# Transformer block with experts on one core: the second biases as one weighted product, the experts' steps written out, and their opening moved into self-attention's drain

**Trace summary.** The page is one execution under the profiler, slowest core; times in us unless marked ns, Lnnn a source line. Parts: engine busy times, 40 slices in busy tenths (PEclk is TensorE's granted clock), DMA queues, the critical chain, the costliest instruction groups (busy, mean ns, idle before and its releaser), DMA issues.

```text
span 1391.7 us, 45724 instructions
## 1 busy us (share of the span) xinstructions
PE 1292.1 (93%) x15671; PEld 976.8 (70%) x15671; DVE 1167.6 (84%) x3416; ACT 1114.4 (80%) x1886; POOL 712.9 (51%) x557
## 2 busy tenths in 40 slices
PE   5898999999997699986999999999999999999998
PEld 3676778778776588843767667777777777777776
DVE  4799988999998689887999988788878887889885
ACT  3598999999996657655898978888888888888886
POOL 7276777777776865531444433333333333333333
PEclk9899999999998679997999999999999999999999
DMA  5875766766763288800000000000000000000000
GB/s 157 231 211 161 188 187 181 191 185 186 195 172 90 42 216 219 220 14 1 2 1 0 0 1 1 0 0 0 0 0 0 0 0 0 2 8 15 8 17 16
DMA packets 196207, 108.54 MB, mean 78 GB/s; under 512 B 89740, under 2 KB 194028, under 8 KB 196076
## 3 DMA queue, kind: packets, MB, share of 16 engines
q1 hardware_dynamic: 122032, 84.65, 21.9%
q10 hardware_dynamic: 74044, 22.17, 7.2%
HBM read 67.62 MB, written 39.03 MB: 77 GB/s over the span
## 4 chain that ended last, share of the span: by engine, by line
PE 46%; DVE 3%; issue 2%; ACT 1%; DVEq 0%; ACTq 0%
PE pair L1787 22%; PE pair L1769 20%; PE pair L1776 2%; PE pair L1808 1%; PE pair L1799 1%; DVE hs L1693 1%; ACT gf L1614 0%; DVE w1p L1046 0%; DVE gl L1679 0%; DVE w2p L1050 0%; DVE rw L38 0%; DVE st L1640 0%; DVE xl L1740 0%; ACT gh L1619 0%; DVE rs L53 0%
## 5 line engine op out<-in xcount | busy, mean ns | idle before, releaser
L1601 POOL TENSOR_TENSOR gl<-gf,gh 128x1024 f16<-128x1024 f32 x128 | 286.5, 2239 | 480.4 <-ACT gh L1619 480.4
L1614 ACT ACTIVATE gf<-pair,b1c 128x512 f32<-128x512 f32 x512 | 327.2, 680 | 98.3 <-PE pair L1769 97.0
L1787 PE MATMUL pair<-w2p,gh 128*128 (+1 forms) x4096 | 357.3, 219 | 0.0
L1787 PE MATMUL pair<-w2p,gl 128*128 (+1 forms) x2048 | 349.6, 219 | 0.0
L1769 PE MATMUL pair<-xh,w1p 128*128 128x512 f16 x1024 | 329.2, 383 | 9.8 <-ACT gf L1614 8.2
L1787 PEld LDWEIGHTS pair<-w2p,gh 128*128 128x128 f16 x4096 | 319.7, 98 | 23.0 <-issue 0.4
L405 POOL TENSOR_TENSOR pl<-p,ph 128x1024 f16<-128x1024 f32 x128 | 273.1, 2134 | 118.5 <-ACT ph L462 118.4
L1619 ACT ACTIVATE gh<-gf 128x1024 f16<-128x1024 f32 x256 | 270.6, 1057 | 24.0
L1679 DVE SCALAR_TENSOR_TENSOR gl<-gf,gh 128x1024 f16<-128x1024 f32 x128 | 160.8, 1256 | 83.5 <-ACT gh L1619 81.3
L1787 PEld LDWEIGHTS pair<-w2p,gl 128*128 128x128 f16 x2048 | 200.3, 98 | 0.0
L1769 PE MATMUL pair<-xl,w1p 128*128 128x512 f16 x512 | 196.1, 383 | 0.0
(11 more groups left out here) (240 smaller groups left out, 2448.8 us busy)
## 6 DMA issues: line engine op xcount, KB each, us to landing
KS<-k_parts_dram SPq DMA_DIRECT2D x64, 384.0 KB, 4.4
k_parts_dram<-kh SPq DMA_DIRECT2D x64, 256.0 KB, 3.4
cx<-in_ctx_dram ACTq DMA_DIRECT2D x30, 512.0 KB, 4.5
k_parts_dram<-kl SPq DMA_DIRECT2D x64, 128.0 KB, 3.6
w1p<-in_L_ffn_w_dram SPq DMA_DIRECT2D x8, 512.0 KB, 5.8
w2p<-in_L_ffn_w_dram SPq DMA_DIRECT2D x8, 512.0 KB, 7.6
QS<-q_parts_dram ACTq DMA_DIRECT2D x128, 24.0 KB
K<-k_parts_dram SPq DMA_DIRECT2D x8, 384.0 KB
```

The lines of the kernel that those rows point to most:

```text
L1601: pool.tensor_tensor(gl[u.m2][:, 0:h, :], gf[u.m2][:, 0:h, :], gh[u.m2][:, 0:h, :], ALU.subtract).then_inc(d_loP, 1)
L1614: act.activation(gf[u.m2][:, c, :], hb[c][:, :], ACT.Gelu, scale=1.0 / WS, bias=b1c[:, u.step.expert(u.e), c]).then_inc(d_g, 1)
L1787: last = pe.matmul(yb[v.m2][:, t * D:(t + 1) * D], g[:, c, t * P:(t + 1) * P], w2p[:, le, part, c, :].rearrange("p a h -> p (a h)"), start ...
```

**Starting point.**

| | us |
|---|---|
| median of 3 runs (1393.76 to 1394.69) | 1394.58 |
| the profiled execution's own time | 1394.39 |
| its span in the profile | 1391.7 |
| TensorE (PE) busy | 1292.1 (93%) |
| VectorE (DVE) busy | 1167.6 (84%) |
| ScalarE (ACT) busy | 1114.4 (80%) |
| GpSimd (POOL) busy | 712.9 (51%) |

**Computes.**

```python
def _moe_layer(x, rw, rb, g, b, w1, b1, w2, b2):
    logits = jnp.einsum('bsh,he->bse', x, rw) + rb
    probs = jax.nn.softmax(logits, axis=-1)
    vals, idx = jax.lax.top_k(probs, K)
    vals = vals / vals.sum(axis=-1, keepdims=True)
    mu = x.mean(axis=-1, keepdims=True)
    xc = x - mu
    xhat = xc * jax.lax.rsqrt((xc * xc).mean(axis=-1, keepdims=True) + EPS)
    xe = xhat[None] * g[:, None, None, :] + b[:, None, None, :]
    h = jax.nn.gelu(jnp.einsum('ebsh,ehf->ebsf', xe, w1) + b1[:, None, None, :], approximate=False)
    y = jnp.einsum('ebsf,efh->ebsh', h, w2) + b2[:, None, None, :]
    expert_out = x[None] + y
    comb = jnp.einsum('bsk,bske->bse', vals, jax.nn.one_hot(idx, E, dtype=x.dtype))
    return jnp.einsum('bse,ebsh->bsh', comb, expert_out)
...
x = x + _L0_xattn_ref(_layernorm(x, axis=-1), ctx_1024, ctx_1024, mask_Bx1x1xS2_if1, ...)
x = x + _L0_attn_ref(_layernorm(x, axis=-1), L0_attn_W_qkv, L0_attn_b_qkv, L0_attn_W_out, L0_attn_b_out)
x = x + _L0_ffn_ref(_layernorm(x, axis=-1), L0_ffn_router_w, ...)
```

**Change tried.**

- The second biases. The product with `pick` at the head of each unit's outputs is gone, and the first product of the bank starts its sum. In its place, once a step, VectorE writes the step's four routing weights per token as float16 parts (`c16`), TensorE transposes them, ScalarE copies them (`cT16`), TensorE multiplies them with `b2R`, which holds all four biases of the layer placed on matching rows, and VectorE adds the product to the step's four tiles at once. `b2R` is built in self-attention with four products.
- The steps. All 32 are written out; there are no loops left in the experts' stage.
- The opening. The statistics and normalisation of the first four tiles, the moments of the first eight, the rest of the attended rows' statistics and the transposition of the first step are done at the end of self-attention. The low parts of layer 0's expert weights 2 and 3 (of 0 to 3) are made in step 0 instead of in self-attention, the high part of expert 3 at the head of the experts' stage, and the last 16 attended tiles in steps 1 and 2. A GELU of one column (`warm`) runs in the drain, and the first tanh comes after the first unit's GELUs.
- The split of later weights comes after units 2 and 3 of a step, not 0 and 2.

```diff
-        pick = sb(whole, "pick", [P, LE, P], F16)
+        b2R = sb(whole, "b2R", [P, L, 4 * D], F16)
...
+        warm = sb(whole, "warm", [P, 1], F32)
+        xc = sb(whole, "xc", [P, 4, D], F32)
+        d_acc, d_hs = sem("d_acc"), sem("d_hs")
+        d_ln, d_x, d_xT = sem("d_ln"), sem("d_x"), sem("d_xT")
...
                             if at in ((6, 3), (7, 0)):
-                                act.wait_ge(e_gain, 1)
+                                act.wait_ge(e_cols, 3)
                                 act.wait_ge(e_w, WLOAD)
                                 high_weights(act, (6, 7).index(at[0]))
-                            if at == (NBLK, 1):
-                                act.wait_ge(c_s, HEAD + 4)
-                                act.wait_ge(e_ln, HEAD + RSTD_STEPS + 1)
-                                for t in range(FIRST_HS):
-                                    attended(act, t)
-                            if at in ((NBLK, 1), (NBLK, 2)):
-                                high_weights(act, 1 + w)
-                            if at == (NBLK, 3):
-                                act.wait_ge(e_b1, LE)
-                                act.activation(b1r[:, :], bank[1][0:LE, 0:F], ACT.Copy).then_inc(e_cols, 1)
                             if f and w == 0:
                                 act.wait_ge(c_xT, f.n + 1)
...
+                            if at in ((6, 1), (6, 2)):
+                                act.wait_ge(e_T, 3)
+                                act.wait_ge(e_pick, 5)
+                                for t in (2 * w - 2, 2 * w - 1):
+                                    own = slice(32 * t, 32 * t + 32)
+                                    act.activation(b2R[own, :, t * D:(t + 1) * D], bank[0][own, :].rearrange("p (l d) -> p l d", l=L), ACT.Copy)
+                            if at == (7, 3):
+                                act.wait_ge(c_s, HEAD + 4)
+                                act.wait_ge(e_ln, HEAD + RSTD_STEPS + 1)
+                                for t in range(8):
+                                    attended(act, t)
+                            if at == (NBLK, 0):
+                                act.activation(warm[:, :], gain[:, 0:1], ACT.Gelu)
+                                high_weights(act, 2)
+                            if at == (NBLK, 1):
+                                for t in range(8, 12):
+                                    attended(act, t)
+                            if at == (NBLK, 2):
+                                act.wait_ge(e_b1, LE)
+                                act.activation(b1r[:, :], bank[1][0:LE, 0:F], ACT.Copy).then_inc(e_cols, 1)
...
-                            if at in ((7, 3), (NBLK, 1), (NBLK, 2), (NBLK, 3)):
-                                le = w % 4 if at[0] == NBLK else 0
-                                dve.wait_ge(e_b1, le + 1)
-                                low_weights(dve, le)
...
+                            if at == (NBLK, 0):
+
+                                dve.wait_ge(d_hs, 8)
+                                for k in range(8):
+                                    dve.bn_stats(st8[:, k, :], hs[:, k, :]).then_inc(d_ln, 1)
+                                dve.wait_ge(d_ln, 8)
+                                for k in range(8):
+                                    dve.bn_aggr(mv8[:, k // 4, k % 4, :], st8[:, k, :]).then_inc(d_ln, 1)
+                            if at == (NBLK, 1):
+                                flat = lambda r: r[:, :, :].rearrange("p i k -> p (i k)")
+                                dve.wait_ge(d_ln, 16)
+                                inverse_deviation(dve, seed, flat(rs8), flat(rw8), flat(rt8),
+                                                  mv8[:, :, :, 1].rearrange("p i k -> p (i k)"), d_ln, 16)
+                                for k in range(4):
+                                    dve.tensor_scalar(xc[:, k, :], hs[:, k, :], mv8[:, 0, k, 0:1], rs8[:, 0, k:k + 1],
+                                                      ALU.subtract, ALU.mult).then_inc(d_x, 1)
+                            if at in ((7, 3), (NBLK, 1)):
+                                le = (7, NBLK).index(at[0])
+                                dve.wait_ge(e_b1, le + 1)
+                                low_weights(dve, le)
+                    def attended_late():
+                        b = slice(HEAD, NT)
+                        done = HEAD + RSTD_STEPS + 1
+                        for t in range(HEAD, NT):
+                            dve.bn_aggr(mv3[:, t, :], st2[:, t, :]).then_inc(e_ln, 1)
+                        dve.wait_ge(e_ln, done + NT - HEAD)
+                        inverse_deviation(dve, seed, rs3[:, b], rw3[:, b], rt3[:, b], mv3[:, b, 1], e_ln, done + NT - HEAD)
+                        dve.scalar_tensor_tensor(nb3[:, b], mv3[:, b, 0], -1.0, rs3[:, b], ALU.mult, ALU.mult).then_inc(e_ln, 1)
+
                     blocks(step, prepare)(dve)
-                    dve.wait_ge(e_T, 2)
+                    dve.wait_ge(c_st, 2 * NT)
+                    attended_late()
+                    dve.wait_ge(e_T, 4)
                     dve.tensor_tensor(b1c[:, :, :].rearrange("p x c -> p c x"),
                                       bank[0][:, 0:FC * LE].rearrange("p (c x) -> p c x", c=FC),
                                       cols[:, 64:64 + LE * FC].rearrange("p (x c) -> p c x", c=FC), ALU.add)
+
...
+                            if at == (6, 0):
+                                pe.wait_ge(c_vn, NBLK)
+                                pe.wait_ge(e_pick, 5)
+                                pe.wait_ge(e_b2, 3)
+                                for l in range(L):
+                                    last = pe.matmul(bank[0][:, l * D:(l + 1) * D], place[:, l, :, :, :].rearrange("p t g e -> p (t g e)"),
+                                                     b2p[:, :], start=True, stop=True)
+                                last.then_inc(e_T, 1)
...
-                    pe.wait_ge(e_cols, 4)
+                    pe.wait_ge(d_x, 4)
+                    pe.wait_ge(c_oc, NT)
+                    for k in range(4):
+                        last = pe.transpose(bank[6][:, k * P:(k + 1) * P], xc[:, k, :], ident[:, :])
+                    last.then_inc(d_xT, 1)
+                    pe.wait_ge(e_cols, 5)
...
                 run(0, -1, False, attend=False)
                 run(0, 0, False)
-                with eng.Fori(0, SPLITS // 2) as it:
-                    for k in range(2):
-                        run(it, 1 + k, False, splits=True)
+                for s in range(1, 1 + SPLITS):
+                    run(0, s, False, splits=True)
                 if ready:
                     ready()
-                with eng.Fori(SPLITS // 2, LAST // 2 - 1) as it:
-                    for k in range(2):
-                        run(it, 1 + k, False)
-                with eng.Fori(LAST // 2 - 1, NSTEP // 2 - 2) as it:
-                    for k in range(2):
-                        run(it, 1 + k, True)
-                run(0, NSTEP - 3, True)
+                for s in range(1 + SPLITS, NSTEP - 2):
+                    run(0, s, s >= LAST - 1)
                 run(0, NSTEP - 2, True, moments=False)
...
+                        if u and e == 2:
+                            act.wait_ge(d_tc, u.step.n + 1)
+                            wait(act, d_P, u.step.n)
+                            act.activation(cT16[:, :], lbk[:, 64:128].bitcast(F16), ACT.Copy).then_inc(d_cc, 1)
...
-                        if f and e == 3:
-                            act.wait_ge(d_r, RSTEPS * (f.n + 1))
+                        if f and e == 1 and not u:
+                            high_weights(act, 3)
+                            for t in range(12, 16):
+                                attended(act, t)
+                        at = (u.step.n, e) if u and isinstance(u.step.n, int) else None
+                        if at in LATER:
+                            if LATER[at][0] == HEAD:
+                                act.wait_ge(e_ln, HEAD + RSTD_STEPS + 1 + NT - HEAD + RSTD_STEPS + 1)
+                            for t in range(*LATER[at]):
+                                attended(act, t)
+                        weighed = u.step if at == (0, 0) else f if u and f and e == 3 else None
+                        if weighed:
+                            act.wait_ge(d_r, RSTEPS * (weighed.n + 1))
                             act.activation(th[:, :, :], z[:, :, :], ACT.Tanh).then_inc(d_th, 1)
-                    for t in range(FIRST_HS, HEAD):
-                        attended(act, t)
+                    LATER = {(1, 1): (16, 20), (1, 3): (20, 24), (2, 1): (24, 28), (2, 3): (28, NT)}
                     steps(act, unit, high_weights)
 
...
-                        dve.wait_ge(d_acc, 4 * E * f.n + 4 * E)
+                        if isinstance(f.n, int) and f.n < NBLK:
+                            dve.wait_ge(d_hs, 4 * f.n + 4)
+                        else:
```

(129 more changed lines are left out.)

79 lines of the change are left out of this document (31 added, 48 removed).

**Estimate beforehand.** TensorE was taken as the limit in the experts' stage; 9 us (middle steps) + 1 (other steps) + 3 (loop ends) + 11 (opening) = 24 us, so 1394.6 - 24 = 1370 us, range 1360 to 1380.

**Effect.** Faster: a run takes 0.91% less time than it did.

The changed kernel takes 1381.78 us (median of 4 runs, 1380.24 to 1382.62), the kernel before 1394.17 us beside it. The ratio is 0.9909, with a 95% interval of 0.9897 to 0.9922: 12.4 us faster, where 24 us were forecast and at least 14.6 us allowed for. The profiled execution has a span of 1378.5 us.

A forecast was written before the change was run, and what follows sets the result against it.

The forecast's parts named there:

- The opening: Self-attention ends 4 to 5 us later, first GELU starts about 12 us earlier, 1 us lost in first steps: 11 us.
- The middle steps: Some 17 experts' steps where VectorE has room (80.40 of 100 us): about 9 us gained from TensorE's lighter bias work.
- four bias products less one: Each experts' step: TensorE's work falls by some 0.5 us, 16 us in all, about 9 us gained in middle steps.
- loop ends: Experts' loops written out: 3 us gained, since middle windows lack 0.65 us of 100 and the written-out end 0.01.
- The steps that the forecast took as even: First steps and last eight, VectorE with next to no room (94.42, 89.94 of 100 us): almost no gain.
- The last seven steps: Within the forecast's last eight, where final sums are added and VectorE is at 89.94 of 100 us: almost no gain.
- The strongest way to slower: VectorE becomes the limit in every experts' step, each of 32 growing by 1 us: 1416 us; chance of slower 0.05.

**Why the prediction was wrong.**

The direction held and the time fell outside the range: 1381.8 us against 1370 us. The main cause of what was measured: the opening gained 13.6 us net and the 16 middle steps 14.6 us, but steps 0 to 6 lost 12.8 us and the last seven 2.2 us, where the forecast had put almost nothing, because TensorE waits there for VectorE's larger and later work; 7.3 us of it is one wait. By luck the opening and the middle together gave 4 us more than forecast, 28.2 instead of 24 us, so the miss is 12 us and not 16. Taken step by step:

- The opening. The forecast was that the first GELU would move ahead of the routing and the tanh and that self-attention would end 4 to 5 us later, 12 us net. The mechanism was right. The first GELU starts at 632.13 us, as forecast, and the wait of 8.15 us for it is gone. The time from the first bias to the first transposition in step 0 fell from 27.0 to 9.4 us in the changed kernel, and it was 9.0 to 10.1 us in each of the five kernels run with the new opening, against 26.7 us in the one with the old; the drain grew from 21.3 to 25.2 us. Net 13.6 us. Two kernels that both have written-out steps and one bias product per unit, and differ in the opening and the place of the weight splits alone, spend 47.9 us (old) and 34.7 us (new) from self-attention's last scores to the first transposition, and took 1390.9 and 1385.2 us.
- The middle steps. The forecast was 12 us: 9 from four bias products less one, 3 from loop ends. From step 7 to step 23 the gain was 14.6 us. With the loops of the kernel before written out and nothing else changed, that stretch fell by 7.7 us (23.16 to 22.69 us a step); with the biases put back per unit in the changed kernel it rose by 7.2 us (22.27 to 22.70). So the biases were priced about rightly and the loops too low, at 3 us, and in the wrong place. The 0.65 us of 100 that the windows of the kernel before lack is idle time of 0.16 us ahead of the router's products in every step, not at the loop ends: both steps of a loop's pair take 23.15 to 23.17 us.
- The steps that the forecast took as even, with 1 us of loss in the first ones. This is the step that failed. It held that VectorE has next to no room in the first and last steps, and then counted "almost no gain" where the sign was a loss. Two things were missing:
  - The wait for the split weights. In the changed kernel TensorE stands 7.3 us at the head of step 7 for the last split, whose low part had been moved behind unit 3 of step 6; that step took 32.4 us, 6.9 more than before. With the wait alone moved to step 8 the step took 23.5 us and the kernel 1374.9 us. The forecast read the diff's move of the split without asking who waits for its last piece; the wait in that place was in the trace of the kernel before, where TensorE's list of waits from 640 us on has `PE pair L1769 <- DVE w2p L1050: 1.7, 1, 1.7`. This is most of the miss of 11.8 us: 8.2 us in the trace, 5 to 7 us in the times.
  - VectorE's and ScalarE's moved work. From step 0 to step 6 the changed kernel loses 6.0 us against the kernel before. Spreading ScalarE's rows over four steps instead of two gave 1.6 us back; moving three weight parts back into the drain gave 0.6 us there and cost 2.4 in the drain; putting the biases back per unit gave 1.2 us. The rest is open; 4.1 us of waiting in step 0, for the first routing weights' parts and for VectorE's output, were read from the timeline and not tried.
- The last seven steps. A loss of 2.2 us instead of a small gain. TensorE waits about 0.7 us in most of these steps for xl, the low half of the next input, behind VectorE's longer queue, which takes back what the fewer products give. With the biases per unit, VectorE is freed of the addition and two conversions, those waits are gone and the seven steps take 158.9 instead of 161.9 us. Of the loss, 1.6 us stand in a single step of 24.6 us, where a VectorE subtraction ran beside GpSimd's (below); in another kernel with the same code there it took 23.0 us.
- The strongest way to slower, VectorE as the limit of every step, came true only there and in the early steps: in the 16 middle ones TensorE stayed at 99.90 to 99.99 us of 100, with VectorE at 92. The room that the forecast read from the kernel before, VectorE at 80.40 us of 100, did not carry over: with only the loops written out, and no work added, it was 91.18.

So the weighted product, the change's first part, takes four products from TensorE in each step and is worth 7.2 us in the middle, but hands back 3.0 us at the end, 1.2 at the start and 1.8 in the wait at step 7; about 2 us remain in the trace. With the biases back per unit the changed kernel took 1385.2 us, 3.5 us more.

**What to carry to other kernels.**

When work moves from the limiting engine to another, price each stage by the other engine's room there: where it has none, count a loss, not zero. Its busy share is not its room: a part of it can be time in which it is held up. When an instruction that feeds a one-time wait is moved, ask when its last piece is now done and who stands at that wait, and put such a wait where the data are first used: here one line was worth 5 to 7 us, more than the bias change. And measure a stage between marks that both kernels have, because a longer stage and a shorter one can cancel in the total.

**What the runs showed of the hardware.**

A small VectorE operation can take ten times as long while GpSimd runs. In the kernel after, in step 0, the two engines' timeline has

```profile
639.85 2.17 POOL L1649 TENSOR_TENSOR gl<-gf,gh 128x1024 f16<-128x1024 f32 x1 [2.46 <-ACT gh L1671]
639.87 0.17 DVE L1784 TENSOR_SCALAR sel<-sel 128x16 f32<-128x16 f32 x1
...
640.07 1.99 DVE L1787 SCALAR_TENSOR_TENSOR comb<-th,sel 128x16 f32<-128x16 f32 x1
```

The combination of 16 elements, 0.18 us elsewhere, ended at 642.06 us, when GpSimd's subtraction ended (642.02), and one operation of the moments (4 elements, 0.16 us elsewhere) took 2.01 us in the same way, from 651.76 to 653.77 us, beside GpSimd's subtraction from 651.62 to 653.75 us. The Trainium skill, SBUF — State Buffer, "Who interferes with whom", says that a VectorE instruction with two SBUF inputs contends with a GpSimd instruction that reads SBUF, and that the order of issue decides which of the two blocks. The trace agrees for these two, where GpSimd started first.

The same instructions in one of the last seven steps meet in both orders. In the kernel after, the step of 24.6 us:

```profile
1272.23 2.13 POOL L1649 TENSOR_TENSOR gl<-gf,gh 128x1024 f16<-128x1024 f32 x1 [3.12 <-ACT gh L1671]
1272.36 3.09 DVE L1731 SCALAR_TENSOR_TENSOR gl<-gf,gh 128x1024 f16<-128x1024 f32 x1
```

and in the kernel that has three weight parts back in the drain and TensorE's wait at step 8, with the same code there, a step of 23.0 us:

```profile
1267.39 1.22 DVE L1733 SCALAR_TENSOR_TENSOR gl<-gf,gh 128x1024 f16<-128x1024 f32 x1
1267.49 3.12 POOL L1652 TENSOR_TENSOR gl<-gf,gh 128x1024 f16<-128x1024 f32 x1 [3.33 <-ACT gh L1674]
```

About 0.1 us between the two starts decides whether VectorE or GpSimd is the one that is long, and the step differs by 1.6 us.

Such a stall falls on whichever small operation meets it, so VectorE's room in a step depends on the meeting, and its busy share of 92 us in 100 contains such stalls. The last operation of the routing from 850 to 950 us (count, busy us, mean ns), in the kernel before and in the one with only its loops written out:

```profile
L1729 DVE SCALAR_TENSOR_TENSOR z<-top,lg 128x16 f32<-128x16 f32 x5 | 0.9, 174 | 0.2
...
L1723 DVE SCALAR_TENSOR_TENSOR z<-top,lg 128x16 f32<-128x16 f32 x4 | 8.0, 1992 | 0.1
```

Each of the four long ones ended 0.03 to 0.04 us after a GpSimd subtraction that had started about 0.2 us before it.

The loops of the kernel before cost TensorE 0.47 us in each middle step. In each, its queue does two register operations for the router's products, which begin 6.25 us after the transposition instead of 5.92 us with the steps written out, where these operations are absent. That the operations are the cause was not tried.

In the 7.3 us of waiting for the split weights (800.3 to 807.6 us in the kernel after) TensorE's granted clock fell to the lower level. The windows before and behind the wait:

```profile
795.00:800.00 5.00, 5.00 (x59) 3.61 (x57) 4.66 (x15) 4.51 (x7) 1.93 (x1) 1.00 0.01 3
...
807.50:811.00 3.50, 3.41 (x9) 1.20 (x10) 1.02 (x4) 1.34 (x2) 0.00 (x0) 0.50 0.00 0
```

0.50 is 1.2 of 2.4 GHz; products behind the wait take 0.63 us instead of 0.38, and the 12 hidden products there 4.8 us, against 2.6 us in the kernel before at the same place, where the wait was 1.7 us. So the wait cost more than its own length: with it moved to step 8, the step fell by 8.9 us.
